# Own projection's bias by a product of two rows on TensorE, its copy out of PSUM on ScalarE

## The edit

Bias is kept as two rows of one operand: row 0 is its rounded high part (made by ScalarE, once), row 32 the remainder (made by VectorE, once, in group 5). A second operand has ones in rows 0 and 32 and zeros elsewhere. After the twelve products of the own projection of each tile, one more product over 64 rows adds the bias in PSUM. The copy of bank 5 into `t_t` is then a plain copy on ScalarE at step k = 2 of the next tile; the last tile's copy stands ahead of the first table conversion (`count_part`) on ScalarE.

```diff
+            bias_r = counting.enter_context(nc.sbuf_tensor("bias_r", [P, D], F32R))
+            two_rows = counting.enter_context(nc.sbuf_tensor("two_rows", [P, P], F32R))
...
                         m = T.matmul(ps[:, bank, :], a[i][:, c, :], b[j][:, c, :],
-                                     start=(c == 0 and p == 0), stop=(c == DC - 1 and p == 2))
+                                     start=(c == 0 and p == 0), stop=(k >= 2 and c == DC - 1 and p == 2))
+                if k == 1:
+                    if w == 0:
+                        pe.wait_ge(s_bl, 2)
+                    m = T.matmul(ps[:, 5, :], two_rows[0:64, :], bias_r[0:64, :], start=False, stop=True)
                 if k % 2:
                     m.then_inc((s_self, s_zp)[k // 2], 1)
...
+            def keep_self(w):
+                act.wait_ge(s_self, w + 1)
+                A.activation(flat(t_t[:, w:w + 1, :]), ps[:, 5, :], ACT.Copy).then_inc(s_selfc, 1)
+
+            act.wait_ge(s_vec, 48)
+            A.activation(bias_r[:, :], bias_b[:, :], ACT.Copy).then_inc(s_bh, 1)
             for g in range(NG):
...
+                if k == 2 and w >= 1:
+                    keep_self(w - 1)
                 if k == 3 and w + 1 < NT:
                     normalise(w + 1)
...
-            act.wait_ge(s_self, NT)
+            keep_self(NT - 1)
             count_part(0, 0)
...
-            def keep_self(w):
-
-                dve.wait_ge(s_self, w + 1)
-                V.tensor_tensor(flat(t_t[:, bass.ds(w, 1), :]), ps[:, 5, :], bias_b[:, :], ALU.add).then_inc(s_selfc, 1)
-
...
-                if k == 2 and w >= 1:
-                    keep_self(w - 1)
+                if g == 5:
+                    dve.wait_ge(s_bh, 1)
+                    V.tensor_tensor(bias_r[32:64, :], bias_b[32:64, :], bias_r[32:64, :].bitcast(F32), ALU.subtract).then_inc(s_bl, 1)
+                    V.tensor_scalar(two_rows[:, :], ones_f[:, :], ident[:, 0:1], ident[:, 32:33], ALU.mult, ALU.add).then_inc(s_bl, 1)
...
                     if q == NT // 2:
-                        keep_self(NT - 1)
                         z_low(NT - 1)
```

More of the change, by code:

```diff
@@ L324, in gnn_moe @@
         s_win = sem("windows_known")
+        s_bh, s_bl = sem("bias_high"), sem("bias_low")
         s_w0, s_w0b = sem("windows_begin"), sem("windows_spread")
```

## The program it belongs to

```python
xn = _layernorm(x)
h_self = jnp.einsum('nd,od->no', xn, W_self)
neigh_sum = jax.ops.segment_sum(xn[src], dst, num_segments=n)
neigh_mean = neigh_sum / jnp.maximum(deg, 1.0)[:, None]
h_neigh = jnp.einsum('nd,od->no', neigh_mean, W_neigh)
h = h_self + h_neigh + bias
x = x + layernorm(h) * gamma + beta
# then x = x + moe(layernorm(x)): router, two shared experts, top 6 of 64 experts
```

## The kernel as it stood

| what | value |
|---|---|
| median of three runs | 797.75 us |
| the profiled execution, its own time | 795.85 us |
| its span in the profile | 794.1 us |
| granted TensorE clock, mean | 0.981 |
| PE, DVE, ACT, POOL busy over the span | 723.8, 616.0, 562.2, 294.5 us |
| L1308 DVE (`keep_self`) | 10 calls, 0.68 us each |
| L577 PE (edge counts) | 160 products, 368 ns each |
| L1253 DVE (`add_half`) | 80 calls, 570 ns each |
| chain that ended last: TensorE, issue, VectorE, DMA | 57%, 18%, 11%, 6% |

### Its profile

How to read it: one execution, slowest core, us unless ns; L and a number is a source line. 1 busy time by engine, 2 the same in 40 slices (tenths; PEclk the granted TensorE clock), 3 DMA queues, 4 the chain that set the end, 5 groups by cost and what they waited for, 6 DMA issues and landing times.

```text
span 794.1 us, 15302 instructions
## 1 busy us (share of the span) xinstructions
PE 723.8 (91%) x3559; PEld 576.5 (73%) x3560; DVE 616.0 (78%) x1354; ACT 562.2 (71%) x988; POOL 294.5 (37%) x207
## 2 busy tenths in 40 slices
PE   2499998999999999899999999999999999999960
PEld 1266666877777777687888888887888878888840
DVE  6999997688878885779887866888867796877820
ACT  7888873566645665679887866978867886977820
POOL 2000000000000002158666765767665675766530
PEclk9999999999999999999999999999999999999985
DMA  8000019212127003579999997999988998899536
GB/s 295 4 1 1 2 25 218 77 58 75 54 79 319 27 27 86 203 238 329 354 336 318 302 313 230 278 303 349 312 292 226 282 354 289 273 302 289 137 41 132
DMA packets 56291, 155.50 MB, mean 196 GB/s; under 512 B 12943, under 2 KB 13071, under 8 KB 55408
## 3 DMA queue, kind: packets, MB, share of 16 engines
q1 hardware_dynamic: 34224, 117.94, 41.1%
q0 software_dynamic: 22016, 37.00, 21.4%
HBM read 141.39 MB, written 35.10 MB: 222 GB/s over the span
## 4 chain that ended last, share of the span: by engine, by line
PE 57%; issue 18%; DVE 11%; DMA 6%; ACT 4%; POOL 1%; ACTq 1%; POOLq 1%; DVEq 0%
PE ps L798 39%; PE ps L618 10%; DMA xs<-beta 4%; PE ps L791 3%; DVE w_lo L1632 2%; PE ps L811 2%; DMA xn<-t_rows,tokidx 2%; DVE st L1403 1%; ACT w_hi L1086 1%; PE ps L666 1%; PE ps L606 1%; DVE xs L1430 1%; DVE zone L1427 1%; ACT sil L1099 1%; DVE zone L1423 1%
## 5 line engine op out<-in xcount | busy, mean ns | idle before, releaser
L492 POOL DMA_INDIRECT xn<-t_rows,tokidx x91 | 123.8, 1360 | 248.6 <-DVE tokidx L1573 195.1
L1632 DVE TENSOR_TENSOR w_lo<-wbufs,w_hi 128x1024 fp32r<-128x1024 f32 x128 | 155.8, 1218 | 4.6 <-ACT w_hi L1086 3.1
L798 PE MATMUL ps<-w_hi,xt_hi 128*128 128x512 f32 x364 | 148.4, 408 | 3.3 <-DVE w_lo L1632 2.6
L798 PE MATMUL ps<-w_hi,xt_lo 128*128 128x512 f32 x364 | 142.4, 391 | 0.0
L798 PE MATMUL ps<-w_lo,xt_hi 128*128 128x512 f32 x364 | 142.1, 390 | 0.0
L1086 ACT ACTIVATE w_hi<-wbufs 128x1024 fp32r<-128x1024 f32 x128 | 129.4, 1072 | 3.6 <-PE ps L618 1.7
L496 POOL DMA_INDIRECT out<-t_t,tokidx x49 | 90.0, 1836 | 67.3 <-ACT t_t L1110 48.9
L496 POOL DMA_INDIRECT odd_sums<-t_t,tokidx x42 | 73.6, 1753 | 53.7 <-issue 33.5
L1651 DVE TENSOR_TENSOR hh<-ps,sil 128x256 f32<-128x256 f32 x91 | 38.6, 424 | 66.7 <-ACT sil L1099 66.0
L1099 ACT ACTIVATE sil<-ps 128x256 f32<-128x256 f32 x91 | 34.8, 383 | 71.0 <-PE ps L798 70.8
L798 PEld LDWEIGHTS ps<-w_hi,xt_hi 128*128 128x128 f32 x364 | 68.4, 188 | 19.9 <-DVE w_lo L1632 5.0
(11 more groups left out here) (247 smaller groups left out, 1568.3 us busy)
## 6 DMA issues: line engine op xcount, KB each, us to landing
wbufs<-expert_w SPq DMA_DIRECT2D x64, 1536.0 KB, 9.7
xs<-beta POOLq DMA_DIRECT2D x1, 2560.0 KB, 29.0
t_rows<-zone SPq DMA_DIRECT2D x10, 256.0 KB, 2.0
out<-xs SPq DMA_DIRECT2D x10, 256.0 KB, 2.5
odd_sums<-xs SPq DMA_DIRECT2D x10, 256.0 KB, 2.0
out<-odd_sums POOLq DMA_DIRECT2D x1, 2560.0 KB, 15.3
xs<-x SPq DMA_DIRECT2D x1, 2304.0 KB
zone<-shared_gu SPq DMA_DIRECT2D x1, 2048.0 KB, 11.8
```

What stands on the lines that cost most here:

```text
L492: g.indirect_dma_start(gx[h][e % U], None, t_dram, listed(e, h), bounds_check=N - 1, oob_is_err=False).then_inc(done, 16)
L798: m = T.matmul(ps[:, bank, :], a[i][:, c, :], b[j][:, c * D:(c + 1) * D], start=(c == 0 and p == 0), stop=(c == chunks - 1 and p == 2))
L1632: V.tensor_tensor(w_lo[s % 2][:, cols], wbuf[s][:, cols], w_hi[s % 2][:, cols].bitcast(F32), ALU.subtract).then_inc(e_wl, 1)
```

## Timing with the edit

New time over old: 1.0049, so close to no change.

After the change the kernel takes 801.54 us (median of 20 runs, 797.03 to 804.82), beside 797.85 us of the kernel before in the same job (20 runs). The ratio is 1.0049 with an interval of 1.0034 to 1.0064: slower by about 3.9 us, where 794.8 us had been predicted. The profiled execution of after took 803.11 us, at a mean granted clock of 0.978.

A forecast was written before the change was run, and what follows sets the result against it. VectorE was taken to bound the counting stage, whose savings reach the end through the beta transfer. The sum 2.7 + about 1 for slack - 0.8, near 3 us, gave 794.8 us, between 791.0 and 798.5.

The forecast's parts named there:

- 2.7 us won by taking VectorE's add away: Counting stage: one VectorE call less per tile, at most 4.8 us, of which about 2.7 us over eight tiles was expected.
- about 1 more for slack: Counting stage: a little more gain where the loop has slack, about 1 us.
- 0.8 lost to the making of the operands: Full counting stage: VectorE makes two small operands once, estimated at 0.6 to 0.9 us, entered as 0.8.
- VectorE sets the pace: Counting stage: VectorE is busy 19.74 of 20 us, TensorE 19.14 and ScalarE 17.75, all with little room.
- removing its add wins 0.30 to 0.35 us per tile: Counting stage: the call occupies 0.60 us, but VectorE would wait for TensorE's count, so it wins about 0.3 to 0.35.
- The product on TensorE: Counting stage: one added product of about 0.25 us per tile, within TensorE's remaining idle time.
- what the stage saves reaches the end: Counting stage's end: the last normalised tile releases the beta transfer, 28.98 us from 113.60, through which the chain of waits runs.
- The slower outcome that was named: Counting stage: ScalarE last in each tile, TensorE's gaps growing about 0.5 us per tile, neighbour stage delayed, 802.5 us; slower: chance 0.10.

## Afterwards

### Why the prediction was wrong

A gain of 3 us was forecast, 794.8 us; the kernel came out at 801.54 us, 1.0049 of before (1.0034 to 1.0064), a loss of about 3.9 us.

**The main cause is that the counting stage became longer, not shorter.** The prediction's sum for this stage was 2.7 us won by taking VectorE's add away, about 1 more for slack, and 0.8 lost to the making of the operands. Its last tile should so have been normalised about 3 us earlier. It was normalised 1.41 us later (113.89 us instead of 112.48). If that reaches the end, as the prediction had it, 4.4 of the 6.7 us between forecast and measurement lie there. That VectorE sets the pace, and that removing its add wins 0.30 to 0.35 us per tile because TensorE is not far behind, came near: with ScalarE's copy alone (no product, bias left out) a tile took 9.24 us instead of 9.52, a gain of 0.28. The microsecond for slack did not show: that kernel's beta transfer, which starts on the last tile, started 2.15 us earlier than before, not 3.7. Two terms of the sum were mis-sized:

- The product on TensorE was put at 0.25 us per tile, within TensorE's idle time, and so at nothing in the sum. It took 0.57. TensorE, busy 19.14 of 20 us before, had 20.00 of 20 after, and of the 0.28 us per tile only 0.11 was left (9.41 us). The length of the product was the smaller trouble, its 64 rows the greater: the weight loader stood 0.35 us ahead of it and 0.24 us behind it. With the same product over all 128 rows both were gone, it took 0.23 us, and a tile took 9.28 us.
- The operands, made once, were put at 0.6 to 0.9 us of VectorE. They took 1.03 us there, ScalarE's part (0.61 us) was not counted, and the product that needs them, queued ahead of the next counts, held TensorE for 1.73 us. The third tile came 2.18 us late, 0.51 of it from ScalarE's part. With 0.11 us per tile the seven remaining tiles won 0.77 us back, which leaves 1.41. With the operands made by GpSimd the stand of TensorE was gone, but VectorE lost 1.07 us while GpSimd worked and the third tile was not earlier (48.45 us, against 48.00). So the price of the stand is read from the trace and not confirmed by taking it away.

The Trainium skill, in "TensorEngine Tiling (Array Packing)", section Key Properties, says that changing the tiling mode, not just the tile, drains TensorE. The idle 0.35 and 0.24 us around the 64-row product, gone with 128 rows, would agree with that; that a 64-row product is such a change no run here shows. In "TensorE: Matmul & The Clock Gate", section "Why this matters for your kernels", the Trainium skill says that a single product over 32 rows takes the same time as one over 128. No run here has 32 rows or a product by itself; in a stream of 128-row products the one over 64 took 0.57 us and the one over 128 took 0.23, and for such a stream the measurement decides.

**The other part of the loss goes with a wait of 4.65 us on TensorE ahead of the second stage, which the change made.** The step that failed is "what the stage saves reaches the end". The transfer of beta is indeed a gate, in the chain of both kernels, but the prediction did not ask who else arrives at it. TensorE finished the neighbour sums 4.2 us earlier than before (146.10 instead of 150.30): 1.3 us because it started the last tile's neighbour projection earlier (it waits 0.59 us for the low part instead of 2.89), 1.3 because the products after that came 0.23 us apart and no longer 0.43, and 1.5 because ten of the neighbours' products, which took 4.12 us before, now take 2.58. Its next work hangs on the transfer of beta, and that ended at the same time as before (142.81 and 142.58). So TensorE stood still, and the ten products behind the wait took 4.12 us instead of 2.59, at a granted clock of 0.83 instead of 1.00 over those 10 us. Before has lower-clock stretches as well, but ahead of the second stage's first tile, to which TensorE still came in time.

With 18 unused products put into the wait, and all else of the change left in, the kernel took 1.0005 of before (0.9990 to 1.0020). With 18 tiny products, 0.59 us in all, it took 1.0032 (1.0015 to 1.0048). Filling the wait thus returned 2.2 to 3.5 us of the 3.9, the smaller figure against the tiny products and the larger against the plain change. The interval of the smaller one runs from 0.4 to 3.9 us. With 4.4 us from the counting stage this adds up to the 6.7 within these intervals.

**What is shown of the way the wait costs time, and what isn't.** Shown, in every trace with a wait of 4.3 to 5.6 us: a lower clock and slower products directly behind it, and a second stage that is 0.3 to 1.1 us longer up to its last tile than in the five traces without (90.64 to 90.68 us). Not shown: where the rest of the 2.2 us and more is lost. Most of the 7.3 us by which the profiled executions differ, 4.4, arises in the first expert, where ScalarE waited 2.36 us for a transfer, TensorE then stood 2.18 us, and its products came at the lower clock (0.66 from 330 to 340 us). That stretch doesn't follow the wait: three kernels with a wait of 4.7 to 5.6 us (ScalarE's copy alone, the operands by GpSimd, the tiny products) don't have it. The clock of 0.83 from 230 to 240 us doesn't either: it stays with the wait filled, and with the operands made by GpSimd, at a wait of 5.59 us, it was 1.00. So a rival stands: that the median moves with how often such a late transfer strikes, and that the wait has little to do with it. With one trace of each kernel it can't be decided.

Two more measurements bear on it. With the copy alone the gate opened 2.7 us earlier than before (second stage at 139.90, against 142.60), and the kernel still took 1.0021 of before (1.0003 to 1.0040); TensorE waited 4.68 us there too. That run's total carries the missing bias, which sends other tokens to the experts, so it supports the reading and doesn't prove it. With the transfer split in two, so that it holds nothing back, the change has no such wait and takes 0.9992 of before (0.9965 to 1.0020), where before with the same split takes 0.9971 (0.9954 to 0.9988). Without the wait the two lie 0.0021 apart, 1.7 us, with overlapping intervals: less than the 3.9 us of the change as it stands, and still no gain.

**The slower outcome that was named did not happen.** It had ScalarE come last in each tile, at 0.5 us per tile. The 802.5 us given for it is near the measured time, but by another way: ScalarE was busy 19.22 of 20 us and the tiles became shorter, not longer.

**Open.** With the product alone, VectorE copying the result out, the kernel took 1.0087 of before (1.0057 to 1.0118, four runs): the transfer starts 3.5 us later, which is half of the 7 us, and the wait there is only 1.35 us. The other half is unexplained. And from the first expert's second half to the end, where the traced kernels that compute the same do the same work, the traces take from 458.7 us (before) to 463.7 (the product over 128 rows), so a single trace prices nothing there to better than some microseconds. The split of the 3.9 us into wait and counting stage is therefore known only roughly: 2.2 to 3.5 us against 0.4 to 1.4 us.

### What to carry to other kernels

When one engine is made faster ahead of a transfer, ask what the others do when they reach the point that it gates: an engine that came just in time will stand. Here the kernel took 2.2 to 3.5 us less with the stand filled, though the traces find only 0.3 to 1.1 us of that directly behind it. In a stage where TensorE is nearly full, price an added product with the weight loads around it, and give it the row count of its neighbours even if most rows are zero. Look where an operand made once is first needed: a product queued ahead of other work holds all of that work until the operand is there. And before a slow stretch in one trace is put down to a change, look for it in the traces of the other kernels that share the supposed cause.

### What the runs showed of the hardware

- A product over 64 rows between products over 128 cost 0.57 us, the same product over 128 rows 0.23; the difference is idle time of the weight loader before and after it.
- After a stand of 4.65 us (and of 5.40 us with the tiny products) TensorE's products came at about half speed for a while: ten took 4.12 and 3.98 us instead of 2.59. With 4.29 us of useless products in the stand, and 1.10 us of it left, they took 2.59.
- Shorter stands had the same behind them: 2.89 us in the kernel before (products 0.43 us apart instead of 0.23, the lower of the clock's two levels, 1.2 instead of 2.4 GHz), and 2.18 us in the first expert after the change. Behind the same twenty products of one column (2.29 us in all) ten products took 4.12 us in the kernel before and 2.58 after the change: the stand alone doesn't tell.
- Two small elementwise operations took GpSimd 1.35 and 3.40 us, and VectorE 0.68 and 0.35. While GpSimd worked on them, a pair of VectorE's 128x1024 subtractions took 3.42 us instead of 2.35.
